# Radial stage reordered within a macro, and two pieces of the attention stage moved from VectorE to ScalarE

**Trace summary.** The page is one execution under the profiler, slowest core; times in us unless marked ns, Lnnn a source line. Parts: engine busy times, 40 slices in busy tenths (PEclk is TensorE's granted clock), DMA queues, the critical chain, the costliest instruction groups (busy, mean ns, idle before and its releaser), DMA issues. The chain is left out here.

```text
span 21933.4 us, 289089 instructions
## 1 busy us (share of the span) xinstructions
PE 16436.7 (75%) x71478; PEld 10703.4 (49%) x71478; DVE 15768.2 (72%) x29707; ACT 7192.3 (33%) x22162; POOL 14402.6 (66%) x12485
## 2 busy tenths in 40 slices
PE   3000067777776899999999999996888867777898
PEld 2000034444444555555555555554555555555677
DVE  4670056666664799999999999996555546566589
ACT  0000011111111455555555555553444422222222
POOL 0787765565562688888888888885777757777200
PEclk9999998888885899999999999997999989999867
DMA  3111133333333333333333333333554554444300
GB/s 145 60 40 56 56 81 98 98 98 98 98 98 66 82 92 93 93 94 92 93 92 93 94 93 93 92 93 89 145 144 143 145 122 114 114 115 115 67 13 10
DMA packets 1677631, 2038.37 MB, mean 93 GB/s; under 512 B 738646, under 2 KB 1178186, under 8 KB 1666966
## 3 DMA queue, kind: packets, MB, share of 16 engines
q0 software_dynamic: 550672, 962.87, 18.5%
q1 hardware_dynamic: 1106630, 999.26, 14.6%
q10 hardware_dynamic: 20160, 74.11, 0.8%
HBM read 1376.36 MB, written 658.69 MB: 93 GB/s over the span
## 5 line engine op out<-in xcount | busy, mean ns | idle before, releaser
L1692 POOL DMA_INDIRECT att_from_src<-table_src,att_records x1808 | 2558.0, 1415 | 690.2 <-issue 548.9
L1692 POOL DMA_INDIRECT att_from_dst<-table_dst,att_records x1808 | 2505.5, 1386 | 550.9 <-issue 550.9
L1464 POOL DMA_INDIRECT rad_gathered<-table,rad_records x1808 | 1795.3, 993 | 1420.1 <-DMA rad_records<-records 843.8
L671 PE MATMUL lin_total<-lin_terms,lin_same_node 128*128 128x320 f32 x7232 | 2091.8, 446 | 428.5 <-issue 286.5
L787 PE MATMUL mes_total<-mes_terms,mes_same_node 128*128 128x272 f32 x7232 | 1864.3, 415 | 644.6 <-DVE mes_terms L751 643.3
L614 POOL DMA_INDIRECT lin_gathered<-table,lin_records x1808 | 1915.4, 1059 | 606.9 <-issue 502.7
L724 POOL DMA_INDIRECT mes_terms<-h,mes_records x1808 | 1908.9, 1056 | 608.9 <-issue 520.5
L376 POOL DMA_INDIRECT records<-bucket_records,bucket_place_i x1616 | 1786.6, 1106 | 649.8 <-issue 492.1
L787 PEld LDWEIGHTS mes_total<-mes_terms,mes_same_node 128*128 128x128 f32 x7232 | 1409.3, 199 | 1099.4 <-DVE mes_terms L751 629.7
L671 PEld LDWEIGHTS lin_total<-lin_terms,lin_same_node 128*128 128x128 f32 x7232 | 1379.9, 195 | 1140.3 <-issue 538.5
L656 ACT ACTIVATE lin_terms<-lin_gathered,lin_records 128x160 f32<-128x160 f32 x3616 | 1201.6, 414 | 1307.6 <-DMA lin_gathered<-table,lin_records 1264.0
(11 more groups left out here) (321 smaller groups left out, 39383.3 us busy)
## 6 DMA issues: line engine op xcount, KB each, us to landing
sums<-lin_sums SPq DMA_DIRECT2D x452, 320.0 KB
sums<-mes_sums SPq DMA_DIRECT2D x452, 272.0 KB
att_row<-features_ordered SPq DMA_DIRECT2D x452, 256.0 KB
sums<-rad_sums SPq DMA_DIRECT2D x452, 192.0 KB
features_ordered<-rad_turned SPq DMA_DIRECT2D x452, 166.0 KB
att_rbf<-features_ordered SPq DMA_DIRECT2D x452, 160.0 KB
rad_records<-records SPq DMA_DIRECT2D x452, 128.0 KB
att_records<-records SPq DMA_DIRECT2D x452, 128.0 KB
```

Of the source, the lines that this page charges most:

```text
L671: last = nc.tensor.matmul(total[b % 2][:, k, 0:HALF], eq[:, b % 2, g, :], terms[:, b % 2, g, 2 * k:2 * k + 2, :].rearrange("p k w -> p (k ...
L1464: pool.indirect_dma_start(out=rows_g[:, b, g, :], out_offset=None, in_=e.tab0[:, :], in_offset=bass.IndirectOffsetOnAxis(ap=rec[:, b, g, S ...
L1692: pool.indirect_dma_start(out=to[:, c, g, :], out_offset=None, in_=table[:, :], in_offset=bass.IndirectOffsetOnAxis(ap=rec[:, b, g, col:co ...
```

**Old kernel.**

| | before |
|---|---|
| median of 3 runs | 22015.28 us (21988.33 to 22025.55) |
| profiled execution, time | 21935.23 us |
| profiled execution, span | 21933.4 us |
| PE busy | 16436.7 us (75%) |
| DVE busy | 15768.2 us (72%) |
| POOL busy | 14402.6 us (66%) |
| ACT busy | 7192.3 us (33%) |

**Task.**

```python
# layer 0, "radial": per edge
h = silu(edge_features @ W_fc1 / sqrt(12))          # 12 -> 100
w = h @ W_fc2 / sqrt(100)                           # 100 -> 192
m0a = w0 * e0 * y0
m0b = w3 * einsum('eui,ei->eu', e1, y1) / sqrt(3)
m1a = (w1 * e0)[:, :, None] * y1[:, None, :]
m1b = w2[:, :, None] * (e1 * y0[:, :, None])
ns, nv = segment_sum(mid_s, dst), segment_sum(mid_v, dst)
...
# layer 1, "attention": per edge, after logits a and values val_s, val_v
ex = exp(a - amax[dst])
m2_s, m2_v = _cg_tp(val_s, val_v, y0, y1, ...)      # products with y0, y1, y2, y3
hs, hv = m2_s @ Ws_vlin, m2_v @ Wv_vlin
agg = segment_sum(ex * h, dst) / segment_sum(ex, dst)
```

**Patch.** Radial stage: the weights get two PSUM buffers, and the turned features one in place of two; TensorE handles features and inner layer one macro ahead and the sums one macro behind, and its sums are cut into two halves with the inner layer's first matmul between them; VectorE makes the features one macro ahead, the messages at offset 0 and the fold one behind. The loads of records and the stores of sums are issued at other offsets. ScalarE gets a copy of 44 columns of the records (`place`), and the loads of the second records go out in pairs. Attention stage: VectorE's mask instruction is replaced by four Square activations and one Relu on ScalarE (`same`); of the 20 blocks of the product, five (blocks 3 to 7, all with the factor y0) are scaled within ScalarE's copy out of PSUM, which is split in two, and VectorE multiplies the other 15 in two instructions.

```diff
-        wide, rows_g = sb("records", [P, U, G, S + REC]), sb("gathered", [P, U, G, D])
-        feat, rec, turned = wide[:, :, :, 0:S], wide[:, :, :, S:], sb("turned", [P, U, G * P])
+        wide, rows_g = sb("features", [P, U, G, S + BY]), sb("gathered", [P, U, G, D])
+        feat, rec, turned = wide[:, :, :, 0:S], sb("records", [P, U, G, REC]), sb("turned", [P, U, G * P])
         act_h, eq = sb("hidden", [100, 2, G * P]), sb("same_node", [P, 2, G, P])
         ws, wv2, wv3 = sb("weighted_s", [P, G, 2, S]), sb("weighted_v", [P, G, 3, V]), sb("dot_v", [P, G, 3, V])
         dots, mid = sb("dot_terms", [P, G, 3, V]), sb("messages", [P, 2, G, AW])
         acc, rec2 = sb("sums", [P, U, AW]), sb("records2", [P, U, REC2 + 1])
-        T, hid, pw = [ps(f"turned{b}") for b in range(2)], ps("hidden_linear"), ps("weights", 1024)
+        T, hid, pw = ps("turning"), ps("hidden_linear"), [ps(f"weights{b}", 1024) for b in range(2)]
...
-            pipeline(sp, macros, (3, load), (2, load2), (1, features), (-1, store))
...
+            pipeline(sp, macros, (1, features), (-2, store), (2, load2), (4, load))
...
-                w = pw[:, :].rearrange("p (g w) -> p g w", g=G)
+                w = pw[b % 2][:, :].rearrange("p (g w) -> p g w", g=G)
...
-            pipeline(dve, macros, (2, features), (1, messages), (0, fold))
+            pipeline(dve, macros, (1, features), (0, messages), (-1, fold))
...
+            def place(b, i):
+                act.wait_ge(rec_loaded[b], 16 * (i + 1))
+                after(act, T_made, U * i + (b - U + 1))
+                nc.scalar.copy(wide[:, b, :, S:], rec[:, b, :, 0:BY]).then_inc(placed, 1)
...
-            pipeline(act, macros, (2, turn), (2, hidden))
+            pipeline(act, macros, (1, turn), (1, hidden), (2, place))
 
         @block.tensor
         def _(pe):
             def turn(b, i):
                 pe.wait_ge(feat_made, U * i + (b + 1))
-                after(pe, T_copied, U * i + (b - 1))
+                pe.wait_ge(placed, U * i + (b + 1))
+                after(pe, T_copied, U * i + b)
...
-                after(pe, mid_made, U * i + b)
+                after(pe, mid_made, U * i + (b - 1))
                 for g in range(G):
-                    last = nc.tensor.matmul(pw[:, 256 * g:256 * g + W], act_h[:, b % 2, g * P:(g + 1) * P],
+                    last = nc.tensor.matmul(pw[b % 2][:, 256 * g:256 * g + W], act_h[:, b % 2, g * P:(g + 1) * P],
...
-            def sums(b, i):
-                pe.wait_ge(mid_made, U * i + (b + 1))
-                after(pe, folded, U * i + (b - 1))
-                for g in range(G):
-                    last = nc.tensor.matmul(total[b % 2][:, 0:AW], eq[:, b % 2, g, :], mid[:, b % 2, g, :],
-                                            start=g == 0, stop=g == G - 1)
-                last.then_inc(summed, 1)
-
-            pipeline(pe, macros, (2, turn), (1, weights), (0, sums), (2, hidden))
+            def sums(tiles):
+                def f(b, i):
+                    pe.wait_ge(mid_made, U * i + (b + 1))
+                    after(pe, folded, U * i + (b - 1))
+                    for g in tiles:
+                        last = nc.tensor.matmul(total[b % 2][:, 0:AW], eq[:, b % 2, g, :], mid[:, b % 2, g, :],
+                                                start=g == 0, stop=g == G - 1)
+                    if tiles[-1] == G - 1:
+                        last.then_inc(summed, 1)
+                return f
+
+            pipeline(pe, macros, (1, turn), (-1, sums((0, 1))), (1, hidden), (-1, sums((2, 3))), (1, weights))
...
-                dve.wait_ge(rec_loaded[b], 16 * (i + 1))
-                after(dve, sums_done, m - U + 1)
-                nc.vector.tensor_tensor(eq[:, b], spread(e.lane[:, :], 1, G), spread(rec[:, b, :, LOCAL], 2, P),
-                                        ALU.is_equal).then_inc(cmp_done, 1)
...
-                nc.vector.tensor_tensor(zt, zt, spread(rec[:, b, :, BY:BY + 20], 3, V), ALU.mult)\
+                nc.vector.tensor_tensor(zt[:, :, 0:3], zt[:, :, 0:3], spread(rec[:, b, :, BY:BY + 3], 3, V), ALU.mult)
+                nc.vector.tensor_tensor(zt[:, :, 8:], zt[:, :, 8:], spread(rec[:, b, :, BY + 8:BY + 20], 3, V), ALU.mult)\
                     .then_inc(back_chain, 1)
...
+            def same(b, i):
+                m, c, q = U * i + b, b % 2, (U // 2) * i + b // 2
+                act.wait_ge(rec_loaded[b], 16 * (i + 1))
+                after(act, cmp_done, m)
+                for g in range(G):
+                    last = nc.scalar.activation(apart[:, g, :], e.lane[:, :], ACT.Square,
+                                                bias=rec[:, b, g, LOCAL:LOCAL + 1], scale=-1.0)
+                last.then_inc(apart_done, 1)
+                act.wait_ge(apart_done, m + 1)
+                after(act, sums_done, m - U + 1)
+                nc.scalar.activation(eq[:, b], apart[:, :, :], ACT.Relu, bias=1.0, scale=-FAR).then_inc(cmp_done, 1)
...
-                        nc.scalar.copy(to[:, 3 * V:3 * D], o[:, V:3 * D - 2 * V])
+                        nc.scalar.mul(to[:, 3 * V:8 * V], o[:, V:6 * V], rec[:, b, t, ATTR:ATTR + 1])
+                        nc.scalar.copy(to[:, 8 * V:3 * D], o[:, 6 * V:3 * D - 2 * V])
...
-            pipeline(act, macros, (0, bring(range(G))), (1, values), (0, factor), (0, exps), (1, same_t), depth=U)
+            pipeline(act, macros, (0, bring(range(G))), (1, values), (0, factor), (0, exps), (1, same_t), (1, same), depth=U)
...
+                pe.wait_ge(cmp_done, m + 1)
```

More of the change, by code:

```diff
@@ L1424, in radial_phase @@
         ft_stored = [sem(f"features_stored{b}") for b in range(U)]
-        feat_made, T_made, T_copied = sem("feat_made"), sem("T_made"), sem("T_copied")
+        feat_made, placed, T_made, T_copied = sem("feat_made"), sem("placed"), sem("T_made"), sem("T_copied")
         hid_made, hid_act, w_made = sem("hidden_made"), sem("hidden_active"), sem("weights_made")
@@ L1436, in load, with store @@
                              .rearrange("(p g) r -> p g r", p=P)).then_inc(rec_loaded[b], 16)
+            def store(b, i):
+                sp.wait_ge(folded, U * i + (b + 1))
+                sp.dma_start(e.slots0[bass.ds((U * i + b) * P, P), :], acc[:, b, :]).then_inc(stored[b], 16)
             def features(b, i):
@@ L1441, in features @@
                     .then_inc(ft_stored[b], 16)
-            def store(b, i):
-                sp.wait_ge(folded, U * i + (b + 1))
-                sp.dma_start(e.slots0[bass.ds((U * i + b) * P, P), :], acc[:, b, :]).then_inc(stored[b], 16)
             def load2(b, i):
-                after(sp, rec2_sent[b], 16 * i)
-                sp.dma_start(rec2[:, b, :], e.pre2[:, bass.ds((U * i + b) * (REC2 + 1), REC2 + 1)])\
-                    .then_inc(rec2_loaded[b], 16)
-            pipeline(sp, macros, (3, load), (2, load2), (1, features), (-1, store))
+                if b % 2 == 0:
+                    after(sp, rec2_sent[b], 16 * i)
+                    after(sp, rec2_sent[b + 1], 16 * i)
+                    sp.dma_start(rec2[:, b:b + 2, :].rearrange("p k r -> p (k r)"),
+                                 e.pre2[:, bass.ds((U * i + b) * (REC2 + 1), 2 * (REC2 + 1))])\
+                        .then_inc(rec2_loaded[b // 2], 16)
+            pipeline(sp, macros, (1, features), (-2, store), (2, load2), (4, load))
             for b in range(U):
@@ L1469, in send2 @@
             def send2(b, i):
-                pool.wait_ge(rec2_loaded[b], 16 * (i + 1))
+                pool.wait_ge(rec2_loaded[b // 2], 16 * (i + 1))
                 pool.sem_inc(pool_passed, 1)
@@ L1484, in features @@
                 dve.wait_ge(rec_loaded[b], 16 * (i + 1))
+                after(dve, T_made, U * i + (b - U + 1))
                 nc.vector.tensor_tensor(feat[:, b].rearrange("p g (k r) -> p g k r", k=4),
@@ L1536, in turn @@
                 after(act, hid_made, U * i + (b - U + 1))
-                nc.scalar.copy(turned[0:108, b, :], T[b % 2][0:108, :]).then_inc(T_copied, 1)
+                nc.scalar.copy(turned[0:108, b, :], T[0:108, :]).then_inc(T_copied, 1)
             def hidden(b, i):
@@ L1550, in turn @@
                 pe.wait_ge(feat_made, U * i + (b + 1))
-                after(pe, T_copied, U * i + (b - 1))
+                pe.wait_ge(placed, U * i + (b + 1))
+                after(pe, T_copied, U * i + b)
                 pe.sem_inc(pe_passed, 1)
                 for g in range(G):
-                    last = nc.tensor.transpose(T[b % 2][0:S + BY, P * g:P * g + P], wide[:, b, g, 0:S + BY],
+                    last = nc.tensor.transpose(T[0:S + BY, P * g:P * g + P], wide[:, b, g, 0:S + BY],
                                                e.ident[:, :])
@@ L1610, in attention_phase @@
         tg, vvt = sb("tanh_gate", [3 * V, G * P]), sb("gated_v", [3 * V, 2, G * P])
-        eq = sb("same_node", [P, U, G, P])
+        eq, apart = sb("same_node", [P, U, G, P]), sb("apart", [P, G, P])
```

(5 more changed lines are left out.)

**After the run.** Run time went down by 1.5%.

| | before | after |
|---|---|---|
| median | 22020.42 us (21988.33 to 22031.45, 4 runs) | 21686.22 us (21646.19 to 21702.12, 4 runs) |
| profiled execution, span | 21933.4 us | 21697.1 us |
| radial stage, first to last start of its sums | 3823.5 us, 8.46 a macro | 3759.3 us, 8.32 a macro |
| attention stage, first value product to last sums | 7711.9 us, 17.06 a macro | 7473.3 us, 16.53 a macro |

The kernel became faster, ratio 0.9845 with a 95% interval of 0.9827 to 0.9863, 334 us by the medians, and the forecast had been 860 us. The attention stage gave 239 us and the radial stage, on which 700 us had been forecast, 64 us. (The two profiled spans differ by only 236 us, because the layers behind the attention stage, which are the same, ran 65 us longer in the profile after, at a granted clock of 0.89 against 0.90.)

A forecast was written before the change was run, and what follows sets the result against it. The prediction took the radial stage as bound by a round with no engine full, and the attention stage by VectorE with PE next. Radial 700 plus attention 160 made 860 us less, hence 21160 us, range 20950 to 21450.

The forecast's parts named there:

- The wait for the weights goes away: Radial stage: VectorE's 2.1 us idle a macro, nearly all for the inner layer's single-buffered weights, should go.
- The radial stage then runs at 6.9 us a macro: Radial stage: a macro falls from 8.46 to 6.9 us, 1.55 us less, 700 us in all.
- GpSimd's issues come next: Radial stage: four gathers and one scatter, 5.06 us busy plus five gaps of 0.23 us, take about 6.2 us a macro.
- The slower case, a radial round that stays at 8.4 us: Radial round stays 8.4 us, ScalarE's copies hold PE 0.5 us an attention macro: about 22240 us; slower by over 0.2%: 0.03.
- PE is the next bound of the attention stage and loses nothing: Attention stage: PE stays 16.46 us busy of a 17.04 us macro, so only 0.35 us a macro goes, about 160 us.
- VectorE falls to 15.5 us, ScalarE rises by 2.5 us: Attention stage, a macro: VectorE falls from 16.76 to about 15.5 us busy; ScalarE, 9.6 us, gets 2.5 more, far from full.
- The mask's 0.68 us and the product's 0.70 us were counted alike: Attention stage: VectorE loses 0.68 us of mask and 0.70 of product a macro, and pays about 0.1 for one more instruction.

**Why the prediction was right in direction and wrong in size.**

- **The main cause of the measured gain is the attention stage.** With the attention part of the change alone, and the radial stage as before, the kernel took 21734 us, and so gained 281 us where the whole change gained 334. It has two halves. VectorE's shorter product, with five of its 20 blocks scaled in ScalarE's copies, gave 0.8% of the kernel by itself; the mask moved to ScalarE gave 0.1% by itself, within the noise; both together gave 1.3%, so the mask counts only once the product is shorter. 160 us had been forecast for the stage, and it gave 239 us in the profiles.
- **The wait for the weights goes away: right.** The forecast was that two weights buffers and the new order take VectorE's 2.1 us a macro off. It is 0.05 us after.
- **The radial stage then runs at 6.9 us a macro: this step failed.** The forecast listed what would remain as VectorE, PE and GpSimd, and left out the DMA queue of SyncE. The macro took 8.32 us, a gain of 64 us for 700. What held it, before and after the change, was the store of the turned features, 83 rows of 2 KB, which pass one behind the other in 7.27 us: with the store one row higher, 84, and its data read back at the same row, the kernel after went from 21686 to 20957 us and the macro to 6.77 us; with 107 rows it went up to 22535 us. In the kernel before, the same one row gave only 166 us of the stage, since the old order then held the macro at 8.09 us, with VectorE waiting 2.2 us of it for the weights. The Trainium skill's page DMA: Bandwidth & Descriptors states in its section "Why a DMA increments its semaphore by 16 and not by 1" the rule that fits, a spread over the largest divisor of the outer dimension up to 16, which for 83 and 107 is one engine. The traces agree: 80 ns from row to row with 83 and with 107 rows, 7 ns with 84. A sign stood in the rows of the kernel before: GpSimd waited 381.5 us in 200 macros for records that were asked for three macros ahead.
- **GpSimd's issues come next: right, but hidden, and a little small.** The forecast put its four gathers, its scatter and their gaps at 6.2 us a macro. Only once the store is out of the way (84 rows) do they show, as 6.64 of 6.76 us: 5.24 us busy for 5.06, and 1.40 us of gaps for 1.15. The 6.9 us had 0.7 us of allowance on top that no row gave, so that it lies close to the 6.77 us of a stage without this limit is in part luck.
- **The slower case, a radial round that stays at 8.4 us, came near in number and not in cause.** It named the single turned-features buffer and the fixed order; the same order ran at 6.77 us with the 84-row store. Its other half, 0.5 us a macro in the attention stage from ScalarE's longer copies, did not come. (Its terms add up to about 22215 us, not 22240.)
- **PE is the next bound of the attention stage and loses nothing: half right.** The forecast took PE's busy time of 16.46 us a macro as a floor and took 0.35 of the 0.58 us above it off. PE is busy 98% of the stage after, so it is close to the bound. But its busy time fell too, to 16.25 us. The matmuls of its sums, from 317 to 305 ns each, are about 0.1 us of that; the rest, and why they got shorter, stays open.
- **VectorE falls to 15.5 us, ScalarE rises by 2.5 us: right.** They are 15.7 us and 2.35 us more. ScalarE's longer copies cost nothing visible: PE waited 84.2 us for them in the whole stage, and 83.4 us for the shorter ones before.
- **The mask's 0.68 us and the product's 0.70 us were counted alike: wrong.** With only the mask moved the kernel took 21961 us (ratio 0.9990, no gain clear of noise), with only the product shortened 21795 us (ratio 0.9922). And the product fell by 0.52 us, not 0.60 with its added instruction counted.

**What to carry to other kernels.**

An engine table without a full engine isn't complete: put the DMA queues in it, and look at each entry's time there. A transfer of 192 KB that takes 5 us where one of 320 KB takes 0.35 us points at the transfer ahead of it, and a load that is late although it was asked for macros ahead is a reason to look at the queue before the order. Where a store or load may be padded, try an outer dimension with a large divisor up to 16 (here 84 in place of 83). And take work off an engine where it lies in the round, not where it merely is busy: 0.68 us of mask gave nothing by itself, and 0.52 us off the product (2.82 to 2.30 us) gave 158 us in the stage.

**What the runs showed of the hardware.**

- One row more made a store of 166 KB stop holding its queue: 729 us of the whole kernel. With 83 and with 107 rows the packets of 2 KB started 80 ns apart, and each row that 107 has over 83 cost 0.080 us of the macro; with 84 rows they started 7 ns apart.
- The stall showed in the entry behind the slow store, not in the store itself: 0.25 us for the features, 5.86 us for the sums behind them.
- The mean granted TensorE clock of the radial stage moved with the store's rows at the same matmuls: with the new order 0.79 of full speed at 107 rows (10.23 us a macro), 0.87 at 83 (8.32) and 0.97 at 84 (6.77). With the old order it went the other way, 0.88 at 83 rows (8.46) and 0.85 at 84 (8.09), so a shorter stage did not always have the higher clock. At 84 rows with the new order GpSimd's issues filled the macro, and no run sets the clock apart as a cause.
